# Slice stage: biases folded into corrected weights, maximum and subtraction from PSUM, rows normalised on ScalarE

## The diff under test

The rows are normalised to y = (x - mean) / std + 1, on ScalarE, with a bias computed once. Since a normalised row sums to zero over its 128 features, y sums to 128, and a weight matrix corrected once to W + (b - column sums of W) / 128 gives the product with the bias included: this holds for w_logits and for w_fx. (With the division by sum + 1e-5, the row of w_fx is reached through the means as before, and the ratio is no longer needed.) The additions of b_logits, the ratio, its transpose, and the products of b_fx go. VectorE takes the maximum of each logits bank in PSUM and writes logits minus maximum to SBUF, which GpSimd did. The wait of the next logits product is now for this subtraction. The column sums come from two products by a matrix of ones ahead of the loop.

```diff
-        bf = st.sb("b_fx", [CHUNKS, CHUNKS, P])
+        bf = st.sb("b_fx", [P, INNER])
+        shift = st.sb("shift", [P, TILES])
         y = [st.sb(f"y{s}", [P, HALVES, D + 1]) for s in range(SLOTS)]
         y_t = [st.sb(f"y_t{s}", [P, N]) for s in range(2)]
         sw = [st.sb(f"sw{s}", [P, HALVES * HEADS, SLICES]) for s in range(SLOTS)]
-        top = [st.sb(f"max{s}", [P, HALVES * HEADS]) for s in range(2)]
+        top = st.sb("max", [P, HALVES * HEADS])
+        total = [st.sb(f"total{s}", [P, HALVES * HEADS]) for s in range(2)]
...
-                sp.wait_ge(cleared, 2 + SLOTS)
-                for c in range(CHUNKS):
-                    sp.dma_start(bf[c:c + 1, c, :], a["L3_ffn_b_fx"].rearrange("(c p) -> c p", p=P)[c:c + 1, :]).then_inc(loaded, 16)
+                sp.dma_start(bf[:], row(a["L3_ffn_b_fx"], INNER)).then_inc(loaded, 16)
+                sp.wait_ge(cleared, 1 + SLOTS)
...
                 def turn(n, i, s, inside):
-                    if inside(2):
-                        s2 = (s + 2) % SLOTS
-                        pool.wait_ge(top_ready, ok(n + 2))
-                        nc.gpsimd.tensor_tensor(sw[s2][:], sw[s2][:], each(s2), ALU.subtract).then_inc(low_ready, 1)
                     if inside(1):
                         s1 = (s + 1) % SLOTS
                         pool.wait_ge(total_ready, ok(n + 1))
-                        nc.gpsimd.tensor_tensor(sw[s1][:], sw[s1][:], each(s1), ALU.mult).then_inc(sw_ready, 1)
+                        nc.gpsimd.tensor_tensor(sw[s1][:], sw[s1][:], total[s1 % 2][:].unsqueeze(2).to_broadcast([P, HALVES * HEADS, SLICES]),
+                                                ALU.mult).then_inc(sw_ready, 1)
...
+                mm(ps_l[1][:], core.ones[:], wf[:], start=True, stop=True).then_inc(fx_columns, 1)
...
+                pe.wait_ge(w_scaled, 1)
+                mm(ps_l[0][:], core.ones[:], wl[:], start=True, stop=True).then_inc(logit_columns, 1)
                 pe.wait_ge(w_ready, 1)
...
-                        pe.wait_ge(added, ok(n + 1))
+                        pe.wait_ge(low_ready, ok(n + 1))
...
-                            nc.tensor.transpose(ps_mt[:, c * P:(c + 1) * P], means[(s - 1) % 2][:, c, :], core.ident[:])
-                        nc.tensor.transpose(ps_rt[0:CHUNKS, 0:P], ratio[(s - 1) % 2][:].rearrange("p c a -> p (c a)"), core.ident[:]).then_inc(t_ps, 1)
+                            last = nc.tensor.transpose(ps_mt[:, c * P:(c + 1) * P], means[(s - 1) % 2][:, c, :], core.ident[:])
+                        last.then_inc(t_ps, 1)
...
-                            out = ps_u[:, c * P:(c + 1) * P]
-                            mm(out, wf[:, c * P:(c + 1) * P], means_t[(s - 1) % 2][:, c, :], start=True, stop=False)
-                            last = mm(out, bf[:, c, :], ratio_t[(s - 1) % 2][:], start=False, stop=True)
+                            last = mm(ps_u[:, c * P:(c + 1) * P], wf[:, c * P:(c + 1) * P], means_t[(s - 1) % 2][:, c, :], start=True, stop=True)
...
+                act.wait_ge(shift_ready, 1)
+
                 def turn(n, i, s, inside):
+                    if inside(3):
+                        s3 = (s + 3) % SLOTS
+                        act.wait_ge(sums_ps, ok(n - 1))
+                        act.wait_ge(y_ps, ok(n - 1))
+                        for h in range(HALVES):
+                            t = (n + 3) * 2 + h
+                            last = a_(y[s3][:, h, 0:D], core.x[:, t, :], ACT.Identity, bias=shift[:, bass.ds(t, 1)], scale=core.rstd[:, bass.ds(t, 1)])
+                        last.then_inc(y_ready, 1)
                     if inside(-1):
                         act.wait_ge(t_ps, ok(n - 1))
                         act.wait_ge(u_ps, ok(n - 3))
-                        a_(means_t[(s - 1) % 2][:], ps_mt[:].rearrange("p (c q) -> p c q", c=CHUNKS), ACT.Copy)
-                        a_(ratio_t[(s - 1) % 2][:], ps_rt[0:CHUNKS, 0:P], ACT.Copy).then_inc(t_ready, 1)
+                        a_(means_t[(s - 1) % 2][:], ps_mt[:].rearrange("p (c q) -> p c q", c=CHUNKS), ACT.Copy).then_inc(t_ready, 1)
...
+                first.step(v.scalar_tensor_tensor(shift[:], core.mean[:], -1.0, core.rstd[:], ALU.mult, ALU.mult))
+                v.tensor_scalar(shift[:], shift[:], 1.0, None, ALU.add).then_inc(shift_ready, 1)
                 first.step(v.tensor_scalar(temp[:], temp[:], 1e-6, None, ALU.max))
                 first.step(v.reciprocal(temp[:], temp[:]))
                 each_head = temp[:].unsqueeze(2).to_broadcast([P, HEADS, SLICES])
                 dve.wait_ge(w_ps, 1)
-                first.step(v.tensor_tensor(heads(wl[:]), heads(ps_m[0][:]), each_head, ALU.mult))
+                v.tensor_tensor(heads(wl[:]), heads(ps_m[0][:]), each_head, ALU.mult).then_inc(w_scaled, 1)
+                dve.wait_ge(fx_columns, 1)
+                first.step(v.tensor_tensor(bf[:], bf[:], ps_l[1][:], ALU.subtract))
+                first.step(v.scalar_tensor_tensor(wf[:], bf[:], 1.0 / D, wf[:], ALU.mult, ALU.add))
                 dve.wait_ge(b_ps, 1)
                 first.step(v.tensor_tensor(heads(bl[:]), heads(ps_m[1][:]), bs[:].unsqueeze(1).to_broadcast([P, HEADS, SLICES]), ALU.add))
-                v.tensor_tensor(heads(bl[:]), heads(bl[:]), each_head, ALU.mult).then_inc(w_ready, 1)
-                dve.wait_ge(w_ready, 1)
+                first.step(v.tensor_tensor(heads(bl[:]), heads(bl[:]), each_head, ALU.mult))
+                dve.wait_ge(logit_columns, 1)
+                first.step(v.tensor_tensor(bl[:], bl[:], ps_l[0][:], ALU.subtract))
+                v.scalar_tensor_tensor(wl[:], bl[:], 1.0 / D, wl[:], ALU.mult, ALU.add).then_inc(w_ready, 1)
 
                 def turn(n, i, s, inside):
                     if inside(-1):
...
                         mine.step(v.reciprocal(rinv[:], rinv[:]))
                         for k in range(2):
                             two = slice(2 * k, 2 * k + 2)
-                            v.tensor_tensor(ratio[sb][:, two, :], sums[k][:, :, D:D + 1], rinv[:, two, :], ALU.mult)
                             last = v.tensor_tensor(means[sb][:, two, :], sums[k][:, :, 0:D], rinv[:, two, :].to_broadcast([P, 2, D]), ALU.mult)
                         last.then_inc(scaled, 1)
                         mine.end()
-                    if inside(3):
-                        s3 = (s + 3) % SLOTS
-                        dve.wait_ge(sums_ps, ok(n - 1))
-                        for h in range(HALVES):
-                            t = (n + 3) * 2 + h
-                            last = v.tensor_scalar(y[s3][:, h, 0:D], core.x[:, t, :], core.mean[:, bass.ds(t, 1)],
-                                                   core.rstd[:, bass.ds(t, 1)], ALU.subtract, ALU.mult)
-                        last.then_inc(y_ready, 1)
                     if inside(2):
                         i2, s2 = i + (s + 2) // SLOTS, (s + 2) % SLOTS
+                        mine = Own(dve, max_steps, n + 2, 2)
                         dve.wait_ge(logits_ps, ok(n + 2))
+                        for h in range(HALVES):
+                            mine.mark(v.tensor_reduce(top[:, h * HEADS:(h + 1) * HEADS], heads(ps_l[h][:]), AXX, ALU.max))
                         dve.wait_ge(sums_ps, ok(n - 2))
                         dve.wait_ge(stored[s2], i2 * 16 + 16)
-                        dve.wait_ge(sw_ready, ok(n))
+                        mine.join()
                         for h in range(HALVES):
-                            last = v.tensor_tensor(sw[s2][:, h * HEADS:(h + 1) * HEADS, :], heads(ps_l[h][:]), heads(bl[:]), ALU.add)
-                        last.then_inc(added, 1)
-                        dve.wait_ge(added, ok(n + 2))
-                        v.tensor_reduce(top[s2 % 2][:], sw[s2][:], AXX, ALU.max).then_inc(top_ready, 1)
+                            each = top[:, h * HEADS:(h + 1) * HEADS].unsqueeze(2).to_broadcast([P, HEADS, SLICES])
+                            last = v.tensor_tensor(sw[s2][:, h * HEADS:(h + 1) * HEADS, :], heads(ps_l[h][:]), each, ALU.subtract)
+                        last.then_inc(low_ready, 1)
+                        mine.end()
                     if inside(1):
                         s1 = (s + 1) % SLOTS
                         mine = Own(dve, total_steps, n + 1, 1)
                         dve.wait_ge(exp_ready, ok(n + 1))
-                        mine.step(v.tensor_reduce(top[s1 % 2][:], sw[s1][:], AXX, ALU.add))
-                        v.reciprocal(top[s1 % 2][:], top[s1 % 2][:]).then_inc(total_ready, 1)
+                        dve.wait_ge(sw_ready, ok(n - 1))
+                        mine.step(v.tensor_reduce(total[s1 % 2][:], sw[s1][:], AXX, ALU.add))
+                        v.reciprocal(total[s1 % 2][:], total[s1 % 2][:]).then_inc(total_ready, 1)
```

More of the change, by code:

```diff
@@ L1957, in make_slices @@
     TWO = 2 * (D + 1)
+    LOADS = 16 * 8
     with Stage(nc, "make") as st:
@@ L1970, in make_slices @@
         sw = [st.sb(f"sw{s}", [P, HALVES * HEADS, SLICES]) for s in range(SLOTS)]
```

(26 more changed lines are left out.)

## What the kernel has to compute

```python
xn     = layernorm(x)                                      # (32, 256, 128)
xm     = xn @ W_x.T + b_x                                  # 8 heads of 64
logits = (xm_per_head @ W_slice.T + b_slice) / max(temperature, 1e-6)
sw     = softmax(logits, -1)                               # 64 slices for each head and node
fx     = xn @ W_fx.T + b_fx
u      = (sw.T @ fx) / (sum of sw over nodes + 1e-5)       # slice tokens, for each head
# then a two-way scan over the slice tokens, and sw @ (tokens) @ out_w.T + out_b added to x
```

## Where the time went without the edit

| what | value |
|---|---|
| median of 3 runs (lowest to highest) | 3671.5 us (3667.91 to 3678.55) |
| profiled execution, and its span | 3672.65 us, 3671.1 us |
| loop of make_slices, first to last addition of the logits bias (32 graphs) | 2821.3 to 3074.1 us |
| of 220 us of the loop (2840 to 3060): TensorE / VectorE / ScalarE / GpSimd busy | 220.0 / 171.3 / 73.4 / 98.5 us |
| VectorE waiting for the logits product in these 220 us | 42.9 us |
| GpSimd waiting for the maximum | 122.8 us |
| granted TensorE clock, mean of the whole kernel / of these 220 us | 0.848 / 0.91 |

### Profiler output for the unedited kernel

How to read it: one execution, slowest core, us unless ns; L and a number is a source line. 1 busy time by engine, 2 the same in 40 slices (tenths; PEclk the granted TensorE clock), 3 DMA queues, 4 the chain that set the end, 5 groups by cost and what they waited for, 6 DMA issues and landing times. The chain is left out here.

```text
span 3671.1 us, 62677 instructions
## 1 busy us (share of the span) xinstructions
PE 2715.6 (74%) x17586; PEld 2286.2 (62%) x17586; DVE 2049.3 (56%) x7215; ACT 1396.5 (38%) x4053; POOL 944.3 (26%) x917
## 2 busy tenths in 40 slices
PE   1853999164697499999998479945522998967877
PEld 1753989154597477777776479934421775436777
DVE  3665455344636767777667624444467774326633
ACT  1521767010296423333222156625631332314433
POOL 0106744300353100000000376353322442012100
PEclk9975999576599789999999589977766997978899
DMA  5121444101334132223320234321100111000034
GB/s 187 57 90 48 139 114 116 55 0 37 94 104 119 32 111 89 103 101 104 110 93 33 76 107 114 96 67 46 40 7 18 63 63 73 0 14 0 0 99 133
DMA packets 243660, 271.09 MB, mean 74 GB/s; under 512 B 41816, under 2 KB 193884, under 8 KB 243420
## 3 DMA queue, kind: packets, MB, share of 16 engines
q1 hardware_dynamic: 221660, 222.01, 19.3%
q0 software_dynamic: 21760, 46.18, 4.2%
HBM read 183.16 MB, written 81.27 MB: 72 GB/s over the span
## 5 line engine op out<-in xcount | busy, mean ns | idle before, releaser
L1469 PE MATMUL _scan_ps_reset_candidate<-x,ident 128*128 128x256 f32 x1024 | 353.9, 429 | 0.0
L648 ACT ACTIVATE top_hidden<-top_ps_up,top_b_up 128x128 f32<-128x128 f32 x960 | 274.9, 369 | 103.4 <-PE top_ps_up L577 97.4
L504 POOL IOTA top_expert_number_int<- 128x8 int32 x2 | 0.3, 138 | 1036.4 <-POOLq L84 1036.4
L577 PE MATMUL top_ps_up<-top_rows_t,top_w_up_here 128*128 128x128 f32 x1920 | 258.3, 278 | 1.4 <-ACT top_rows_t L631 0.6
L585 PE MATMUL top_ps_out<-top_w_down,top_hidden 128*128 x1920 | 254.3, 276 | 0.9 <-DVE top_out L784 0.9
L526 POOL DMA_INDIRECT top_rows_back<-sorted_out,top_slot x192 | 188.9, 984 | 218.4 <-DMA sorted_out<-top_out 138.0
L577 PEld LDWEIGHTS top_ps_up<-top_rows_t,top_w_up_here 128*128 128x128 f32 x1920 | 237.4, 195 | 2.9 <-ACT top_rows_t L631 2.6
L585 PEld LDWEIGHTS top_ps_out<-top_w_down,top_hidden 128*128 128x128 f32 x1920 | 234.4, 193 | 1.4 <-issue 1.4
L784 DVE TENSOR_TENSOR top_out<-top_ps_out,top_b_down 128x128 f32<-128x128 f32 x240 | 69.5, 290 | 241.7 <-PE top_ps_out L585 241.5
L577 PE MATMUL glu_ps_up<-glu_rows_t,glu_w_up_here 128*128 128x128 f32 x1408 | 189.2, 278 | 7.3 <-DVE glu_hidden L774 6.7
L1574 ACT ACTIVATE recur_scan_reset<-_scan_ps_reset_candidate,recur_scan_bias 128x32 f32<-128x32 f32 x256 | 73.6, 288 | 317.9 <-PE _scan_ps_reset_candidate L1469 317.9
(11 more groups left out here) (463 smaller groups left out, 7100.3 us busy)
## 6 DMA issues: line engine op xcount, KB each, us to landing
recur_adj_adj<-adj_band_scaled SPq DMA_DIRECT2D x32, 896.0 KB, 4.6
slice_weights<-make_sw SPq DMA_DIRECT2D x32, 512.0 KB, 2.6
spread_sw<-slice_weights SPq DMA_DIRECT2D x32, 512.0 KB, 3.6
recur_scan_push_adj<-in_push_adj SPq DMA_DIRECT2D x62, 256.0 KB
top_rows<-sorted_in SPq DMA_DIRECT2D x120, 128.0 KB
sorted_out<-top_out SPq DMA_DIRECT2D x120, 128.0 KB
recur_adj_adj<-in_far_adj SPq DMA_DIRECT2D x28, 512.0 KB, 3.9
sorted_in<-table_zeros SPq DMA_DIRECT2D x20, 576.0 KB
```

The costliest lines, as they stand in the source:

```text
L577: last = nc.tensor.matmul(ps_u[n % 2][:, c * P:(c + 1) * P], w_here[n % 2][:, c * P:(c + 1) * P], g_t[n % 2][:], start=True, stop=True)
L648: last = nc.scalar.activation(hid[n % 3][:, c * P:(c + 1) * P], ps_u[n % 2][:, c * P:(c + 1) * P], ACT.Relu, bias=bu[:, bass.ds(expert[n] ...
L1469: return nc.tensor.matmul(out, lhs, rhs, start=start, stop=stop, skip_group_check=True)
```

## Expected

TensorE was taken to bound the loop: 8.15 us a turn falls to about 5.8 us, plus 0.5 us for the clock, 6.4 us expected; 1.75 us x 31 = 54 us less, first steps 2 us more: 3619 us (3602 to 3638).

## On the chip

The edit saved 2.4% of the run time.

The changed kernel takes 3585.49 us (median of 4 runs, 3581.79 to 3598.23) against 3675.03 us (4 runs) for the one before: ratio 0.9755, 95% interval 0.971 to 0.9799.

What follows compares the result with a forecast made beforehand.

Steps and rivals of the forecast that it cites:

- TensorE sets the pace and VectorE is close behind it: Loop of make_slices, 8.15 us a turn: TensorE busy throughout at either clock, VectorE 7.24 of 8.1 us at full clock.
- The bias products cost TensorE 2.3 us a turn: TensorE in the loop: without the four bias products of a graph, product time falls from 3.3 to 1.0 us.
- passes of 0.21 us: TensorE's eight remaining passes: if they stay at 0.21 us each instead of 0.12 us, only 1.7 us is saved.
- The clock still falls and costs 0.5 us a turn; a turn takes 6.4 us: Loop: clock still at half in some stretches, priced at 0.5 us a turn over the sum; 6.4 us a turn expected.
- TensorE's 2.3 and 0.1 us: TensorE savings a turn: 2.3 us from the bias products, another 0.1 us from the ratio transpose.
- the 5.8 us of the forecast: Loop turn on TensorE alone, down from 8.15 us to about 5.8 us.
- First steps cost 2 us, nothing said on the end: New first steps: two products by ones, four VectorE steps and fewer loads cost some 2 us net.
- VectorE 5.3 us with waits, ScalarE has room: Loop: VectorE falls from near 6.4 to about 4.8 us, 5.3 with waits; ScalarE gains about 0.8 on 2.8 us busy.
- Logits banks held for 2.9 us do no harm: PSUM logits banks: held about 2.9 us instead of 1.3 us, still shorter than TensorE's work in between.
- Rows off VectorE bring 1.6 us: VectorE in the loop: loses normalising of the rows, 2 x 0.79 us a turn.
- The slower way (ScalarE holding TensorE back at half clock): Loop: ScalarE, now in it twice, holds TensorE back; 8.6 us a turn, kernel 3686 us; chance of slower 0.02.

## Afterwards

### Why the prediction was wrong: the right mechanism, a saving put 34 us too low

The forecast was 3619 us (3602 to 3638); the kernel takes 3585.5 us. A turn is the work on one graph; the loop has 31 turns from its first to its last logits.

**The main cause, outright.** Before, TensorE ran, for each graph, four products of 128 rows and four bias products of four rows in alternation, and this alternation is what the change got rid of. With only four-row products (zeros by ones) put back into the changed kernel, it took 3665.0 us, against 3585.5 us without and 3675 us for the kernel before; its loop took 244.6 us, against 170.3 and 252.8 us. With the same number of products at 128 rows the loop took 184.8 us (kernel 3614.4 us). With the four-row products behind the others instead of between them it took 196.0 us (3609.7 us). These last two kernels' times do not stand in the order of their loops, because the runs of one of them scatter by 30 us and the stage begins earlier or later; the loops and turns tell more. Each change between 4 and 128 rows costs 0.19 us of TensorE, 1.53 us a turn for eight; the passes themselves cost 0.9 us; and only in the two kernels that alternate does the granted clock fall again and again while the steady loop runs, from 2.4 to 1.2 GHz (a mean of 0.79 in stretches of 8 us).

- *TensorE sets the pace and VectorE is close behind it.* Right. With the bias products alone taken out of the kernel before, a turn fell from 8.15 to 6.57 us, the kernel took 3609.9 us, and VectorE was then busy for 7.86 of 8 us; about 1 us of that in each turn was its row tile waiting for GpSimd, so that what came next behind TensorE was VectorE and GpSimd in turn. The other parts of the change, with four-row products still in, gave 7.89 us. Taking out the products alone is worth 1.58 us a turn, the other parts alone 0.26 us, both together 2.66 us (5.49 us a turn). About 0.8 us comes only with both.
- *The bias products cost TensorE 2.3 us a turn.* Right in size: in the changed kernel 7.49 us a turn at full clock with four-row products, and 5.11 us in its shortest turns without. The forecast gave no reason for passes of 0.21 us, and allowed that they might stay so slow; it is the change of shape.
- *The clock still falls and costs 0.5 us a turn; a turn takes 6.4 us.* This is the step that failed, twice over. First, the forecast took TensorE's 2.3 and 0.1 us from a mean turn of 8.15 us. That mean holds turns of 7.60 us at full clock and turns of 9.29 us with a fall of the clock (12 of 27 in the steady part, where the mean is 8.35 us). At full clock the sum is 7.60 - 2.4 = 5.2 us, so the 5.8 us of the forecast still held more than 0.5 us for the clock, and 0.5 us was put on top. Second, the clock did not fall any more: it was 1.00 in every stretch of the loop from 2846 us on. (5.8 and 0.5 are 6.3, too; the 6.4 us written down have 0.1 us that no term gives.) Measured were 5.49 us a turn over the loop, 0.9 us less than forecast, 28 us in 31 turns.
- *First steps cost 2 us, nothing said on the end.* The steps ahead of the first slice weights cost 4.6 us more. But from the last logits to the last slice tokens 28.2 us became 14.3 us: the alternating products of four graphs, at half clock in part, had stood there one behind the other. With the bias products alone taken out of the kernel before, this end takes 16.6 us; with four-row products put back into the changed one, 24.8 us. These 13.9 us were the second term left out. Loop and end together are 42 us more than forecast; the first steps took 2.6 us of it back, and the profiled run of the changed kernel came to this stage 4.9 us later, which is not of the change.
- *VectorE 5.3 us with waits, ScalarE has room.* Nearly right: VectorE is busy for 5.0 of 5.5 us, and engines now wait for each other by turns (TensorE 0.40 us for the means in one turn, VectorE 0.36 us for the logits in the next). Room in the sums is not room in the order, though: with the subtraction put back on GpSimd, and with it VectorE's wait for GpSimd's multiplication, a turn took 6.45 us with no engine full, as VectorE and GpSimd waited for each other in a ring.
- *Logits banks held for 2.9 us do no harm.* Right: they are held for 2.6 us, and VectorE waits for the logits, not TensorE for the banks.
- *Rows off VectorE bring 1.6 us.* They bring 0.8 us: with the rows normalised on VectorE again, a turn took 6.26 us and the kernel 3599.2 us. The 0.79 us a tile of the kernel before was not work alone: the first tile of each pair took up to 1.38 us and ended with GpSimd's multiplication, the second took 0.34 us.
- *The slower way (ScalarE holding TensorE back at half clock)* did not come about.

In both kernels that alternate, each fall in the steady loop came during the logits product, less than 1 us after the last four-row product had started. That the clock falls because of the slow stretch of alternating passes is what the three kernels with additional products (alternating, at full height, grouped) show together; which property of that stretch counts was not tried. The Trainium skill, "TensorE: Matmul & The Clock Gate" (What's actually happening), says that the clock is set by how busy TensorE has been of late. By that rule the trace agrees in its direction, if the time lost at the changes counts as idle. The profile alone would mislead here: it shows TensorE busy for 8.00 of 8.00 us both in stretches with a mean clock of 1.00 and of 0.79.

### What to carry to other kernels

Do not alternate matmuls of few and of 128 rows in a tight loop (4 rows were measured, other heights were not): fold a bias into the weights, pad the short operand to full height, or put the short ones together (shown here for products whose result nothing reads). When you take a term off a bound engine, take it from the turns at one clock, not from a mean over both, and price the clock once. Ask of the end of a pipeline, too, what of the removed work stood there unhidden. And before you call an engine full, look in its rows for instructions whose time varies: the long ones may be waiting.

### What the runs showed of the hardware

- A change between products of 4 and of 128 rows costs 0.19 us (eight: 1.53 us, two: 0.37 us a turn); the weight load then starts with its product and not 0.11 us ahead of it. Products of four rows beside each other run as fast as full ones, 0.11 us a pass.
- The granted clock fell from 2.4 to 1.2 GHz again and again in the loops that alternate the shapes (mean 0.79 in such stretches of 8 us), each time less than 1 us after the start of the last four-row product, and with no hole on TensorE in the profile; a turn with a fall took 1.7 us longer (9.29 for 7.60 us, and 9.18 for 7.49 us).
- A VectorE tensor_scalar from SBUF to SBUF that met a running GpSimd tensor_tensor ended 0.08 us after it and took up to 1.38 us in place of 0.34 us, while VectorE's operations that read one operand from PSUM ran at their usual 0.41 us beside it. The Trainium skill, "SBUF — State Buffer" (Terms), says that VectorE and GpSimd hold a port pair exclusively for a whole instruction and the loser blocks; the trace agrees for the first kind, and shows no such wait for the second.
